# Building the 96-row attention operands with SBUF-to-SBUF DMAs instead of selection matmuls in a two-chain graph network kernel

## What was changed

For each head, three DMAs copy 32 rows of q (high, high, low) from `qk_part` to `qs`, and three copy 32 rows of k (high, low, high) to `ks`; each moves 64 KB. SyncE issues them, in its own program order with the max rows and the loads and stores. The first four heads of a graph are stacked at its start; after the max rows of a pair come the stacks of the heads four later, which wait for the last `far` matmul of the head that held the slot. ScalarE waits for the DMAs of the first group before it overwrites `qk_part`. The selection matmuls, `pick`, and the copies from PSUM are gone. SyncE's loop over graphs is unrolled.

```diff
     def stack(h):
-        return [("pe", "stack", (h, 0)), ("act", "stack_q", (h,)), ("pe", "stack", (h, 1)),
-                ("dve", "stack_k", (h,))]
+        return [("sp", "stack_q", (h,)), ("sp", "stack_k", (h,))]
...
+            def y_stack(t, dst, parts, b, h):
+                slot = h % QRING
+                sp.wait_ge(*after("y_qk_lo", b, 2 * (h // G) + t + 1))
+                if h >= QRING:
+                    sp.wait_ge(*filled("y", b, "far", h - QRING, NI - 1))
+                elif b:
+                    sp.wait_ge(*filled("y", b - 1, "far", HEADS2 - QRING + h, NI - 1))
+                n = slice(DH * (h % G), DH * (h % G + 1))
+                for r, part in enumerate(parts):
+                    sp.dma_start(dst[DH * r:DH * (r + 1), slot, :].bitcast(F32), qk_part[n, 2 * t + part, :].bitcast(F32))\
+                        .then_inc(S[f"y_stack_{'qk'[t]}{slot}"], 16)
+
+            def y_stack_q(b, h):
+                y_stack(0, qs, (0, 0, 1), b, h)
+
+            def y_stack_k(b, h):
+                y_stack(1, ks, (0, 1, 0), b, h)
...
             def y_all(b):
-                for h in range(HEADS2):
-                    y_max_row(b, h)
-
-            with sp.Fori(1, B - 1) as b:
+                for h in range(QRING):
+                    y_stack_q(b, h)
+                    y_stack_k(b, h)
+                for p in range(HEADS2 // 2):
+                    for h in (2 * p, 2 * p + 1):
+                        y_max_row(b, h)
+                    for h in (2 * p + QRING, 2 * p + QRING + 1):
+                        if h < HEADS2:
+                            y_stack_q(b, h)
+                            y_stack_k(b, h)
+
+            for b in range(1, B - 1):
...
             def y_qk_hi(b, g, t):
                 bank = bank_of("y", "qk", g, t)
                 act.wait_ge(*filled("y", b, "qk", g, t))
+                if g:
+                    for slot in range(QRING):
+                        act.wait_ge(*after(f"y_stack_{'qk'[t]}{slot}", b, 48 * g))
...
-            def y_stack(b, h, t):
-
-                bank = bank_of("y", "stack", h, t)
-                g = h // G
-                pe.wait_ge(*emptied("y", b, "stack", h, t))
-                if h % G == 0:
-                    pe.wait_ge(*after("y_qk_lo", b, 2 * g + t + 1))
-                for part, first in ((0, (2, 3)[t]), (1, (0, 4)[t])):
-                    last = pe.matmul(bank[0:3 * DH, :],
-                                     pick[:, h % G, first:first + 3, :].rearrange("p a n -> p (a n)"),
-                                     qk_part[:, 2 * t + part, :], start=(part == 0), stop=(part == 1))
-                last.then_inc(full("y", "stack", h, t), 1)
...
                 if i == 0:
-                    pe.wait_ge(*after("y_stack_q", b, h + 1))
-                    pe.wait_ge(*after("y_stack_k", b, h + 1))
+                    for t in "qk":
+                        pe.wait_ge(*after(f"y_stack_{t}{slot}", b, 48 * (h // QRING + 1)))
```

More of the change, by code:

```diff
@@ L324, in gnn_stack_kernel @@
         qs, ks = sb("qs", [P, QRING, N], F32R), sb("ks", [P, QRING, N], F32R)
-        pick = sb("pick", [P, G, 7, DH], F32R)
         max2, y_r = sb("max2", [P, 2, NI]), sb("y_r", [P, NI])
@@ L342, in gnn_stack_kernel @@
         y_stats y_aggr y_var y_rstd y_shift y_norm y_hi0 y_hi y_lo y_wh y_rowmax y_small y_brow y_score
-        y_mask y_prob y_wh_added y_recip y_l1 y_bo y_qk_hi y_qk_lo y_v y_stack_q y_stack_k y_near_max y_max_hi y_max_lo
-        y_max_row y_far_prob y_far_sums y_ctx0 y_frecip y_recip_wide y_ctx y_o y_mj_sum y_mj_hi y_mj_lo y_mi y_out y_stored""".split()
+        y_mask y_prob y_wh_added y_recip y_l1 y_bo y_qk_hi y_qk_lo y_v y_near_max y_max_hi y_max_lo
+        y_max_row y_far_prob y_far_sums y_ctx0 y_frecip y_recip_wide y_ctx y_o y_mj_sum y_mj_hi y_mj_lo y_mi y_out y_stored""".split() + [f"y_stack_{t}{k}" for t in "qk" for k in range(QRING)]
         S = {n: sem(n) for n in names}
@@ L357, in gnn_stack_kernel @@
                    y_score=NI, y_mask=NI, y_prob=NI, y_recip=NI, y_l1=NI, y_qk_hi=2 * NG,
-                   y_qk_lo=2 * NG, y_v=2, y_stack_q=HEADS2, y_stack_k=HEADS2, y_near_max=HEADS2 * NI,
+                   y_qk_lo=2 * NG, y_v=2, **{f"y_stack_{t}{k}": 48 * HEADS2 // QRING for t in "qk" for k in range(QRING)}, y_near_max=HEADS2 * NI,
                    y_max_hi=HEADS2, y_max_lo=HEADS2, y_max_row=32 * HEADS2, y_far_prob=HEADS2 * NI,
@@ L426, in y_released @@
                     "qk": lambda: ("y_qk_lo", a[0] * 2 + a[1] + 1), "v": lambda: ("y_v", a[0] + 1),
-                    "stack": lambda: ("y_stack_k" if a[1] else "y_stack_q", a[0] + 1),
                     "near": lambda: ("y_near_max", a[0] * NI + a[1] + 1),
@@ L800, in _ @@
                         "y_l1_brow": y_l1_brow, "y_l1_prob": y_l1_prob, "y_qk_hi": y_qk_hi,
-                        "y_stack_q": y_stack_q,
                         "y_max_hi": y_max_hi, "y_far_prob": y_far_prob, "y_far_sums": y_far_sums,
@@ L1091, in _ @@
                        "x_ffn2": x_ffn2, "y_turn": y_turn, "y_l1_proj": y_l1_proj, "y_l1_f2row": y_l1_f2row,
-                       "y_l1_rows": y_l1_rows, "y_l1_pv": y_l1_pv, "y_qk": y_qk, "y_v": y_v_, "y_stack": y_stack, "y_near": y_near,
+                       "y_l1_rows": y_l1_rows, "y_l1_pv": y_l1_pv, "y_qk": y_qk, "y_v": y_v_, "y_near": y_near,
                        "y_max_turn": y_max_turn, "y_far": y_far, "y_far_pv": y_far_pv,
@@ L1111, in _ @@
             step(dve.memset(ks[3 * DH:P, :, :].bitcast(F32), 1.0))
-            step(dve.memset(pick[:, :, :, :].bitcast(F32), 0.0))
             step(dve.memset(wh1[:, :, D1 + 2:D1 + 4], 1.0))
@@ L1115, in _ @@
             dve.wait_ge(s_id, 6)
-            for k in (2, 3, 5):
-                step(dve.tensor_copy(pick[:, :, k, :], ident[:, :].rearrange("p (h d) -> p h d", h=G)))
             dve.wait_ge(s_load, 16 * N_LOADS)
@@ L1378, in y_v_sum @@
                                   rows["bv"][:, None, :].broadcast_to([P, 2, D]), ALU.add).then_inc(S["y_v"], 1)
[L1380 to L1384, removed]
             def y_near_max(b, h, i):
@@ L1464, in _ @@
                         "y_l1_offsets": y_l1_offsets, "y_l1_score": y_l1_score, "y_l1_sum": y_l1_sum,
-                        "y_qk_lo": y_qk_lo, "y_v_sum": y_v_sum, "y_stack_k": y_stack_k, "y_near_max": y_near_max, "y_max_lo": y_max_lo,
+                        "y_qk_lo": y_qk_lo, "y_v_sum": y_v_sum, "y_near_max": y_near_max, "y_max_lo": y_max_lo,
                         "y_far_recip": y_far_recip, "y_far_norm": y_far_norm, "y_o_sum": y_o_sum,
```

## The computation

```python
h = relu(layernorm(x)); x = x + L0(h)     # 4-head GAT, output GAT, FFN
h = relu(layernorm(x)); x = x + L1(h)     # 1-head GAT
h = relu(layernorm(x)); x = x + L2(h)     # masked attention, 8 heads of 32
h = relu(layernorm(x)); x = x + L3(h)     # graph convolution
...
def L2(h):
    q = split_heads(h @ Wq.T + bq)
    k = split_heads(h @ Wk.T + bk)
    v = split_heads(h @ Wv.T + bv)
    scores = einsum('bhqd,bhkd->bhqk', q, k) / sqrt(32)
    scores = where(adj == 0, -inf, scores)
    out = einsum('bhqk,bhkd->bhqd', softmax(scores), v)
    return merge_heads(out) @ Wo.T + bo
```

## Baseline

| | before |
|---|---|
| median of the timed runs | 3635.01 us (3634.85 to 3637.64) |
| span of the profiled execution | 3631.5 us |
| TensorE matmuls | 2890.2 us busy, 80% |
| VectorE | 2007.8 us, 55% |
| ScalarE | 1418.8 us, 39% |
| GpSimd | 699.6 us, 19% |
| DMA packets | 28024, 30.15 MB |

### One profiled run, no edit

The page is one execution under the profiler, slowest core; times in us unless marked ns, Lnnn a source line. Parts: engine busy times, 40 slices in busy tenths (PEclk is TensorE's granted clock), DMA queues, the critical chain, the costliest instruction groups (busy, mean ns, idle before and its releaser), DMA issues.

```text
span 3631.5 us, 50553 instructions
## 1 busy us (share of the span) xinstructions
PE 2890.2 (80%) x15936; PEld 2121.4 (58%) x15936; DVE 2007.8 (55%) x5494; ACT 1418.8 (39%) x2730; POOL 699.6 (19%) x554
## 2 busy tenths in 40 slices
PE   1658878797887978878797887879788797888867
PEld 1456655656666565655656565565566556566533
DVE  4446564655656455465655656565565646556533
ACT  1224443443444434434343444344344434444322
POOL 0222121311212131121202112131221213122110
PEclk9789989899998989989898998989899898999968
DMA  3000000000000000000000000000000000000000
GB/s 107 1 6 1 9 6 1 13 1 13 1 1 14 1 13 1 14 1 1 13 1 13 1 13 1 1 13 1 13 1 7 8 1 13 1 7 1 7 1 6
DMA packets 28024, 30.15 MB, mean 8 GB/s; under 512 B 2848, under 2 KB 26528, under 8 KB 27680
## 3 DMA queue, kind: packets, MB, share of 16 engines
q1 hardware_dynamic: 27680, 25.96, 2.2%
HBM read 17.04 MB, written 8.39 MB: 7 GB/s over the span
## 4 chain that ended last, share of the span: by engine, by line
PE 49%; issue 25%; DVE 11%; POOL 8%; ACT 5%; DVEq 0%; POOLq 0%; DMA 0%; ACTq 0%; SPq 0%
PE x_bank L863 13%; PE x_bank L468 6%; PE y_bank L1031 6%; PE y_bank L999 4%; PE y_bank L468 4%; PE y_bank L1013 3%; PE y_bank L988 3%; PE y_bank L1015 2%; PE y_bank L1063 2%; DVE elu_e L1279 2%; POOL xp L605 2%; PE x_bank L812 2%; PE x_bank L818 2%; POOL yp L628 1%; DVE y_junk L1392 1%
## 5 line engine op out<-in xcount | busy, mean ns | idle before, releaser
L605 POOL TENSOR_TENSOR xp<-xp,mask_t 128x512 f32<-128x512 f32 x320 | 369.4, 1165 | 1769.8 <-DVE xp L1267 1769.0
L863 PE MATMUL x_bank<-whx,xp 128*128 128x259 f32 x2560 | 611.9, 386 | 41.2 <-ACT xp L699 41.2
L863 PEld LDWEIGHTS x_bank<-whx,xp 128*128 128x128 f32 x2560 | 484.9, 192 | 117.6 <-issue 45.0
L1392 DVE CUSTOM_DVE_ANT_0 y_junk<-mask_n,y_bank 128x512 bf16<-128x512 bf16 x512 | 347.6, 686 | 207.9 <-PE y_bank L999 199.3
L781 ACT ACTIVATE yp<-y_bank 128x512 f32<-128x512 f32 x512 | 297.1, 595 | 334.1 <-PE y_bank L1015 329.6
L699 ACT ACTIVATE xp<-xp,x_d 128x512 f32<-128x512 f32 x320 | 228.3, 718 | 193.0 <-POOL xp L605 192.3
L999 PE MATMUL y_bank<-ks,qs 96*128 96x512 f32 x512 | 258.0, 518 | 50.2 <-DVE max L1392 19.2
L1232 DVE CUSTOM_DVE_ANT_0 elu_e<-mask_n,x_bank 128x512 bf16<-128x512 bf16 x320 | 200.6, 683 | 171.6 <-PE x_bank L818 166.0
L1267 DVE SCALAR_TENSOR_TENSOR xp<-x_bank,x_c,brow 128x512 f32<-128x512 f32 x320 | 231.0, 744 | 94.8 <-ACT brow L694 94.0
L1013 PE MATMUL y_bank<-qs,ks 98*128 98x512 f32 x512 | 252.0, 503 | 21.2 <-ACT yp L781 10.5
L1031 PE MATMUL y_bank<-yp,ones 128*32 128x512 f32 x1024 | 262.4, 610 | 0.0
(11 more groups left out here) (204 smaller groups left out, 5424.0 us busy)
## 6 DMA issues: line engine op xcount, KB each, us to landing
x_in<-in_x_dram SPq DMA_DIRECT2D x16, 512.0 KB, 3.3
out_dram<-y_x SPq DMA_DIRECT2D x16, 512.0 KB, 2.9
qs<-negm SPq DMA_DIRECT2D x256, 2.0 KB
whx<-in_w_heads_dram SPq DMA_DIRECT2D x2, 512.0 KB, 4.3
yp<-in_adj_dram SPq DMA_DIRECT2D x1, 1024.0 KB, 8.5
x_h<-in_a_heads_dram SPq DMA_DIRECT2D x1, 512.0 KB, 6.1
x_in<-in_a_heads_dram SPq DMA_DIRECT2D x1, 512.0 KB, 7.0
y_x<-in_w_out_dram SPq DMA_DIRECT2D x1, 512.0 KB, 10.0
```

What stands on the lines that cost most here:

```text
L605: pool.tensor_tensor(xp[:, n % XRING, :], xp[:, n % XRING, :], mask_t[:, j, :], ALU.add)\
L863: last = pe.matmul(bank[:, 0:D + 3], t, whx[:, j, h % NH, 0:D + 3], start=(j == 0), stop=(j == NI - 1))
L1392: dve.tensor_tensor_reduce(y_junk[:, n % 2, :], mask_n[:, i, :], bank[:, :], 1.0, LOWEST, ALU.add, ALU.max, max2[:, h % 2, i:i + 1]).then_ ...
```

## Forecast, written ahead of the run

The prediction took TensorE, running both chains in one fixed order, to bound the kernel. Removed selection matmuls gain 11 us a graph, stalls for max rows cost 5: 6 us net, 96 us over 16 graphs, giving 3540 us, range 3455 to 3650.

## Timing with the edit

Run time went up by 16.9%.

| | before | after |
|---|---|---|
| median of the timed runs | 3636.32 us | 4254.9 us (4247.63 to 4260.06) |
| ratio | | 1.169 (95% interval 1.167 to 1.171) |
| span of the profiled execution | 3631.5 us | 4248.0 us |
| TensorE matmuls busy | 2890.2 us, 80% | 3038.2 us, 72% |
| VectorE, ScalarE busy | 2007.8, 1418.8 us | 1921.0, 1362.4 us |

A forecast was written before the change was run, and what follows sets the result against it.

The forecast's parts named there:

- TensorE bounds the kernel and runs both chains in one fixed order: Whole kernel: TensorE is busy 80% of the span, held up mostly by its own order; VectorE and ScalarE are not the bound.
- Taking the selection matmuls away is worth about 11 us a graph: On TensorE: 181.6 us of matmuls plus 25.3 us idle ahead, 13 us a graph, leave; about 11 us of that counted.
- 48 more DMAs a graph are no limit by their number: In SyncE's queue: at 0.58 us an issue, new DMAs take 28 us of a 218 us period; landing estimated at 2 us.
- Max rows behind the waiting stacks stall TensorE: At turns between head pairs: next scores start some 11 us later, stalling 1 us at the group-closing turn, 4 us at the other.
- The rival: SyncE's 32-row issues take twice 0.58 us: 14 us a graph lost, about 3860 us, or some 3700; chance of slower 0.13.
- The sum 11 - 5 = 6 us a graph, 3540 us: Whole kernel: 11 us from removed matmuls less 5 us of stalls gives 6 us a graph, 96 us over 16 graphs.

## Afterwards

### Why the prediction was wrong

**The main cause of the loss.** The kernel went from 3636.3 to 4254.9 us because the change halved the number of list entries for building a head's operands (its stack), from four to two, and a table that merges the two chains (x, the first layer; y, the other three layers of the graph before) counts such entries. Chain y ran ahead of chain x, by up to 16 counts. With the DMAs kept and two empty entries a head put back, the kernel took 3606.8 us: 648 us less. With the selection matmuls kept and only the entries counted as two, it took 4228.7 us: 591 us more than before. The cause acts without the DMAs, and the DMAs without it leave the kernel 31 us faster than before.

**How the shift costs time.** TensorE runs a fixed program, and matmuls of chain x used to stand where chain y waits for VectorE and ScalarE. After the shift they stand elsewhere, and TensorE is idle in the gaps: its waits for a normalization grew from 49.3 to 138.8 us, for the low part of an operand from 22.5 to 88.7 us, for row maxima (on the transposes) from 25.2 to 85.8 us, and in the FFN of chain x, which now runs with no chain y beside it, from 3.7 to 53.3 us. This last wait, in the kernel before:

```profile
PE x_bank L907 <- ACT whx L728: 3.7, 1, 3.7
```

These four grew by 266 us, of 468.5 us by which TensorE's idle time grew; the rest lies in other rows. In the kernel with the selection matmuls in the shifted order the idle time grew by 408 to 458 us (some matmuls are missing from its trace), with no stacking DMA in it. Putting back only the order behind the heads gave 3859.6 us: 395 us less, with 253 us left to the kernel whose heads are aligned too. Which part of the heads holds how much of the 253 us was not split.

**What the clock adds.** In the changed kernel the mask matmul of 512 columns takes 0.39 us when it follows other work and 0.65 us behind a wait of 3 us for the max rows:

```profile
1866.41 0.39 PE L1021 MATMUL y_bank<-mask_t,ident_b 128*128 128x512 bf16 x1
...
1878.07 0.57 PE L1019 MATMUL y_bank<-qs,ks 98*128 98x512 f32 x1 [3.03 <-DMA qs<-negm]
1878.44 0.65 PE L1021 MATMUL y_bank<-mask_t,ident_b 128*128 128x512 bf16 x1
```

The stretches right behind the wait for the third normalization tell the same by the granted clock, in the changed kernel (a wait of 7.11 us) and in the one before (1.40 us). Each row has us, busy time of each engine, PEclk, DMA share, GB/s:

```profile
1972.00:1976.00 4.00, 1.97 (x8) 1.57 (x8) 2.01 (x3) 1.25 (x3) 0.69 (x1) 0.50 0.01 4
```
```profile
1710.00:1715.00 5.00, 2.84 (x16) 2.33 (x16) 2.69 (x8) 2.70 (x6) 0.00 (x0) 1.00 0.00 0
```

The clock knows two levels, 1.2 and 2.4 GHz: 0.50 is the lower and 1.00 the higher. The Trainium skill, page "TensorE: Matmul & The Clock Gate", section "HAM oscillation — how this bites in real kernels", describes matmuls that run at the lower level because TensorE waited for a DMA before them. The trace agrees, by the 0.39 and 0.65 us above. The 7.11 us wait was for ScalarE, and the kernel with the selection matmuls in the shifted order, which has no stacking DMA, has the same gap and the same 1.97 us behind it:

```profile
1722.64 1.97 PE L823 MATMUL y_bank<-ident,y_h 128*128 128x128 f32 x8 [7.10 <-ACT y_h L688]
```

Its clock was 0.889 over the whole execution, against 0.916 before and 0.850 in the changed kernel. So the shift alone goes with a part of the clock's fall, and the rest came when DMAs took the place of the selection matmuls. In the shifted order that exchange made the kernel 26 us slower (4228.7 to 4254.9 us), in the old order 31 us faster. The exchange took 168.3 us of selection matmuls off TensorE, but its busy time was no less: 3034.0 us with them (3084 us at most, with what the trace lacks) and 3038.2 us without, so the other matmuls took longer. Moving the max rows ahead, in the shifted order, brought the clock only from 0.850 to 0.862. What else lowers it is not shown.

**Point by point.**

- *TensorE bounds the kernel and runs both chains in one fixed order.* Right, and it is the lever by which the shift acts.
- *Taking the selection matmuls away is worth about 11 us a graph.* Supported, where the clock is kept. With the old order and the max rows ahead of the stacks the clock was 0.920 (0.916 before) and the gain 3637.4 - 3504.7 = 133 us, 8.3 us a graph, with 43 us (2.7 us a graph) still lost to waits for `ks`; together 11.0 us, an estimate that takes the wait at its face value. TensorE's busy time fell by 181 us there, 11.3 us a graph, of which up to 43 us may be 109 mask matmuls that the trace lacks (an estimate, at 0.39 us each).
- *48 more DMAs a graph are no limit by their number; 0.58 us an issue, 2 us to landing.* Right: 587 ns and 2.0 us. But the stacks have a price that the prediction put at nothing: with the old order of the chains TensorE waited 31.1 us in all for the rows of `ks`, 1.9 us a graph, most of it once a graph, 1.7 us before the first maxima. The Trainium skill, page "DMA: Bandwidth & Descriptors", section "Anatomy of one DMA — SWDGE (gpsimd) path", gives a fixed cost of about 2 us for a DMA of another issue path; the 2.0 us for 64 KB measured here, issued by SyncE, go with it.
- *Max rows behind the waiting stacks stall TensorE for 1 us at one turn from a pair of heads to the next (the one that closes a head group) and 4 us at the other, 5 us a graph.* The mechanism and the split were right in the order of the chains that the prediction reckoned with. There one turn stalled for 1.8 to 3.5 us in fifteen graphs and the other for 0.3 us or less; only in the last graph did they stall for 4.8 and 4.7 us. In all it was 51.2 us, 3.2 us a graph. In the shifted order the two turns of one graph stalled for 3.03 and 3.11 us. The price was another matter: moving the rows ahead gave back 102 us, 6.4 us a graph. Of the 112 us between the two profiled executions only 42 us were idle time; the other 71 us are the same matmuls in less busy time, at a granted clock of 0.920 in place of 0.900, which the prediction left out.
- *The rival: an issue of 32 rows takes twice as long, and the kernel ends slower.* It did not take longer (587 against 573 ns). The rival's sum was wrong too: only the twelve issues of stacks would double, which adds 7 us a turn, not 10. The kernel ended slower by another way, which the prediction did not name.
- *The sum 11 - 5 = 6 us a graph, 3540 us.* Here lies the step that failed. The sum took for granted that all other steps keep their places against each other once the stacks are out. As written the kernel measured 4254.9 us; with the places kept by hand it measured 3606.8 us. That lies within the range of 3455 to 3650 us, but the gain was 31 us, 1.9 us a graph, a third of the 6 us of the sum: the lower clock that goes with the waits for max rows, and the waits for `ks`, were not in it. These are a second, smaller miss. The term that failed is the place of the other steps, which the sum put at nothing; it measured +648 us and is larger than every term that was in the sum. It could be read from the code without a trace: a `PACE` that ends at 319, and a list that now has 303 entries.

### What to carry to other kernels

When a change takes entries out of a list that a tuned table, a ring or a merge counts, work out the new order of every engine's program before costing the instructions; here that order was worth 648 us and the instructions 30. To measure a mechanism by itself, put empty entries in the place of what was removed, so that nothing else moves. In a queue that issues in order, put short transfers that are ready and awaited ahead of long groups that wait for something later: that alone was worth 102 us and 103 us, with either order of the chains.

### What the hardware showed that was not expected

- Waits of TensorE cost more than their length. Removing 51.2 us of waits for the max rows, with 12 us more of waits for `ks`, shortened the timed kernel by 102 us; in the profiles idle time fell by 42 us, and busy time of the same 15315 recorded matmuls by 71 us, at a granted clock of 0.920 in place of 0.900.
- The two costs add almost exactly: moving the max rows gave 102 us in a kernel of 3607 us and 103 us in one of 4255 us.
- What the removal of 168 to 182 us of selection matmuls is worth hung on the order of everything else: it made the kernel 31 us faster in the old order and 26 us slower in the shifted one, where the clock fell from 0.889 to 0.850.
